# A macaron block's mixer: squares moved to ScalarE, split input weights stored in one batch and loaded in the next

## The chip, the core and the metric

The kernel runs on one core of a Trainium2 chip. The core has TensorE (PE, matmuls into PSUM), VectorE (DVE), ScalarE (ACT, activation functions), GpSimd (POOL) and SyncE (SP, which issues all DMAs here); 16 DMA engines move data between HBM and SBUF. The engines run their own instruction streams and meet at semaphores only. The metric is device time in microseconds (us), lower is better.

## What is computed

Six stages work on x of 2 x 512 x 256 floats (batch x sequence x width), each added to x: a quantized feed-forward, linear attention, the same feed-forward, a ternary feed-forward, a state-space mixer, and the ternary feed-forward once more. The change touches the mixer alone:

```python
zxbcdt = hidden_states @ W_in
z = zxbcdt[..., :D_INNER]                                  # D_INNER = 4096
xbc = zxbcdt[..., D_INNER:D_INNER + CONV_DIM]
dt = zxbcdt[..., D_INNER + CONV_DIM:]
xbc = _causal_conv1d(xbc, conv_w, conv_b)                  # 4 taps, then silu
...
y = _ssd(x, dt, A, Bm, Cm, CHUNK)                          # 64 heads of 64, chunks of 128
y = y + D[None, None, :, None] * x
yg = y * _silu(z)
rms = jax.lax.rsqrt(jnp.mean(ygr * ygr, axis=-1, keepdims=True) + EPS)
yn = (ygr * rms).reshape(Bsz, S, D_INNER) * norm_w
return yn @ W_out
```

The sum of the squares of yg over all 4096 inner columns is needed for each position, and every column of x and z comes from a matmul with W_in.

## The kernel before

The mixer cuts the 4096 inner columns into 32 tiles of 128 (CT), each two heads. A tile of one batch is a unit: 128 partitions by 512 positions. Two units, A and B, make a turn; 16 turns (PAIR) are batch 0 and 16 are batch 1, numbered 0 to 31 here. It is a software pipeline of two steps: turn g does the front half of its own units A and B and the back half of the units of turn g-1, which are called a_ and b_ (`front` and `back` are their batches). Each engine runs its own `step` function in an order written out by hand, with semaphores m_... counted by unit. Turns 1 to 14 and 18 to 30 are loops (`turns`, lines 918 to 930), the others are written out.

Front half of unit u, with the line of each instruction: TensorE's project_x and project_z (L1182, six matmuls of 128x512 each) multiply the unit's weights with x of the batch. Full precision is had by splitting both into a high and a low part in the fp32r type: weights WH and WL (they lie in the buffers HH and HL, and the trace calls them so), x XH and XL. ACT takes the last convolution tap from PSUM (L1312), VectorE adds three taps (L1466), ACT's silu_x (L1337) and silu_z (L1342) apply silu, TensorE turns x (L1209) and ACT copies it out (L1348, keep_turned). For each of the two heads TensorE forms differences (L1201, L1202), ACT their exponentials (L1318), VectorE the products with the masked matrix (L1474), and the six weighted copies of x (L1485, three a unit).

Back half: TensorE's inter (L1218) and intra (L1228), ACT's decays (L1323, exp of the rows of cs), VectorE's decay (L1495), skip (L1502), both (L1508) and gate (L1516, which makes YG), ACT's scale_out of the output weights (L1330), TensorE's product (L1237). POOL then squares YG into YQ (L1427) and adds YQ to the sums YA of the batch (L1429).

The weights of unit u come from in_w_zx into WZX, 256 KB, two buffers in turn (L945). ACT's keep_high (L1304) rounds them into WH, POOL's keep_low (L1409) forms WL = WZX - WH, both a turn ahead of their use, and both in each batch again, since SBUF holds two units only.

SP issues, in each turn: load_zx(0); load_cse(0) and load_cse(1) (L988), each two rows of cs_rows broadcast to 64 partitions, after the decays of a_ and b_; load_zx(1); the small loads for differences (L950, L951); load_wo(0) and load_wo(1) (L993). ACT switches its function table twice a turn with a warm activation of one column (L1371 silu, L1380 exp).

Of the kernel before, what the change touches and what calls it, by code (L numbers as in the profile page):

```python
# [14 lines left out]
fp32 = mybir.dt.float32  # L15
# [43 lines left out]
def ds(a, n):  # L59
    return bass.ds(a, n)  # L60
# [30 lines left out]
def macaron(nc, a, stages=6):  # L91
    ctx = ExitStack()
    with ctx:
# [37 lines left out]
        csd = nc.dram_tensor("cs_rows", [SH, TOK], fp32, kind="Internal").ap()  # L131

        csm = nc.dram_tensor("cs_split", [BATCH, 2, CT, 2, SEQ], fp32, kind="Internal").ap()
        csn = nc.dram_tensor("csj_split", [BATCH, 2 * CHUNKS, CT, 2, P], fp32, kind="Internal").ap()
# [99 lines left out]
        YG = ma.take(2, SEQ)  # L234
        YQ = ma.take(SEQ)
        YA = ma.take(2, SEQ)
# [621 lines left out]
        def att_sync(sp):  # L858
# [20 lines left out]
            "tensor": ["m_x", "m_z", "m_xt", "m_pi", "m_py", "m_out"],  # L879
            "scalar": ["m_cv", "m_xs", "m_sz", "m_e", "m_wos", "m_wh", "m_xk"],  # L880
            "vector": ["m_c1", "m_c2", "m_conv", "m_t1", "m_t2", "m_t3", "m_yg", "m_xw"],
            "pool": ["m_sq", "m_ya", "m_wl"],
            "sync": [],
# [51 lines left out]
        def mix_sync(sp):  # L935
# [38 lines left out]
            def step(t, front, back, more=True, opening=False):  # L974
                if front is None:
                    return
                b = front

                def next_zx(par):
                    sp.wait_ge(sem("m_wl"), t.at(par))  # L980
                    if isinstance(t.g, int):
                        load_zx(par, (2 * t.g + 2 + par) % UNITS)
                    else:
                        load_zx(par, t.tile(b, 2 + par))

                def load_cse(par):
                    sp.wait_ge(sem("m_e"), t.at(par - 2))
                    sp.dma_start(CSE[:, par, :], csd[ds(t.value(4, 2 * par - 2 * b * UNITS), 2), b * SEQ:(b + 1) * SEQ]  # L988
                                 .unsqueeze(1).broadcast_to([2, SP, SEQ])).then_inc(sem(f"cse_loaded{par}"), 16)

                def load_wo(par):
                    sp.wait_ge(sem("m_wos"), t.at(par - 2))
                    sp.dma_start(WO[:, par, :],  # L993
                                 a["w_out"][ds(t.tile(b, par), 1), :, :].squeeze(0)).then_inc(sem(f"wo_loaded{par}"), 16)

                if more:
                    next_zx(0)
                load_cse(0)
                load_cse(1)
                if more:  # L1000
                    next_zx(1)
                    sp.wait_ge(sem("m_d"), t.head(B, 1))
                    if isinstance(t.g, int):
                        after = t.g + 1
                        load_differences(after // PAIR, 2 * (after % PAIR))
                    else:
                        load_differences(b, t.tile(b, 2))
                load_wo(0)
                load_wo(1)

            turns(sp, step, lambda b: None)
# [159 lines left out]
        def mix_tensor(pe):  # L1171
# [3 lines left out]
            def step(t, front, back, more=True, opening=False):  # L1175
# [11 lines left out]
                def project_x(u):  # L1187
                    pe.wait_ge(sem("m_wl"), t.at(u))
                    pe.wait_ge(sem("m_conv"), t.at(u - 1))
                    project(u % 2, BX, P).then_inc(sem("m_x"), 1)  # L1190
# [100 lines left out]
        def mix_scalar(act):  # L1291
# [7 lines left out]
            def step(t, front, back, more=True, opening=False):  # L1299
                def keep_high(u):  # L1300

                    act.wait_ge(sem(f"zx_loaded{u % 2}"), t.loads(u // 2))
                    act.wait_ge(sem("m_z"), t.at(u - 2))
                    act.activation(WH[:, u % 2, :, :], WZX[:, u % 2, :, :], ACT.Copy).then_inc(sem("m_wh"), 1)  # L1304

# [38 lines left out]
                def keep_turned(u):  # L1344
# [3 lines left out]
                    act.activation(XTK[:, u, :], ps[:, BXT, :], ACT.Copy).then_inc(sem("m_xk"), 1)  # L1348

                fr, bk = front is not None, back is not None  # L1350
                if fr:
# [12 lines left out]
                if bk:  # L1364
                    scale_out(a_)
                    scale_out(b_)
                if not fr:
                    return
                if more:
                    keep_high(A + 2)  # L1370
# [6 lines left out]
                keep_turned(B)  # L1377
                if more:
                    keep_high(B + 2)
                act.activation(warm[:, 1:2], ones[:, 0:1], ACT.Exp)  # L1380

            turns(act, step, lambda b: None)

        def mix_pool(pool):
# [38 lines left out]
            def step(t, front, back, more=True, opening=False):  # L1423
                def add_squares(u):
                    pool.wait_ge(sem("m_yg"), t.at(u))
                    pool.wait_ge(sem("m_ya"), t.at(u - 1))
                    pool.tensor_tensor(YQ, YG[:, u % 2, :], YG[:, u % 2, :], ALU.mult).then_inc(sem("m_sq"), 1)  # L1427
                    pool.wait_ge(sem("m_sq"), t.at(u))
                    pool.tensor_tensor(YA[:, back, :], YA[:, back, :], YQ, ALU.add).then_inc(sem("m_ya"), 1)  # L1429

                if opening:
                    close(0)
                if back is not None:
                    add_squares(a_)
                if more:
                    keep_low(t, A + 2)
                if back is not None:
                    add_squares(b_)
                if more:
                    keep_low(t, B + 2)  # L1440
# [344 lines left out]
```

## Time and profile before

| | |
|---|---|
| median of 3 runs | 1136.58 us (1135.85 to 1138.73) |
| profiled execution | 1135.94 us |
| its span, first to last instruction | 1133.9 us |
| busy: DVE, PE, ACT, POOL | 926.9, 840.8, 585.6, 476.7 us |
| bytes moved by DMA | 56.32 MB, mean 50 GB/s |
| L1427, POOL's squares | 64, 77.5 us |
| L1429, POOL's additions | 64, 93.9 us |
| L1409, POOL's keep_low | 64, 85.5 us |

Times in the profile count from the span's first instruction. The mixer runs from about 390 to 1060 us, its turns from about 447 us. A busy time is the union of an engine's instructions; PE's is modelled, and a timeline row can stand for several instructions in a row (x6). In brackets stands how long an engine was idle before a row and what ended that. Most small tiles lie in one SBUF tensor, which the trace names arena.

### The profile page before, as it was taken

Reading aid. Unit: us, or ns where it says so; the run is one execution under the profiler, and the core shown is the slowest. Engines: PE = TensorE matmul, PEld = TensorE weight load, DVE = VectorE, ACT = ScalarE, POOL = GpSimd, SP = SyncE. Lnnn points to the kernel's source line nnn. Section 1 sums busy time; section 2 is a strip of 40 time slices with the busy share of each in tenths; the row PEclk is TensorE's granted clock in tenths of the full one; section 3 lists DMA queues with packets and bytes.
Section 4 is the critical chain, followed back from the end, with each engine's and each line's share of the span. In section 5 each row is a group of like instructions: output and inputs, shape, how many; then the busy total and the mean of one; then the engine's idle time right before and its main releaser. Section 6 shows DMA issues by size and latency. Waiting matters only on the chain. (4 is left out here: it accounts for less than half of the span.)

```text
span 1133.9 us, 17595 instructions
## 1 busy us (share of the span) xinstructions
PE 840.8 (74%) x4916; PEld 663.0 (58%) x4952; DVE 926.9 (82%) x1324; ACT 585.6 (52%) x960; POOL 476.7 (42%) x384
## 2 busy tenths in 40 slices
PE   4743312316859673899999999998999999999695
PEld 3632211215658543677777777777777777777585
DVE  5978998917975555799999999998999999999654
ACT  3522211103436254667676767676767676767173
POOL 2424366342436521234343434353434343434364
PEclk9966555558969876999999999999999999999898
DMA  5010001011000102212121212121212121311001
GB/s 181 1 47 0 10 0 28 9 28 56 0 1 1 37 1 73 78 55 89 54 89 54 88 58 84 56 88 54 89 55 87 60 82 54 88 54 61 1 1 37
DMA packets 53724, 56.32 MB, mean 50 GB/s; under 512 B 20480, under 2 KB 35584, under 8 KB 53568
## 3 DMA queue, kind: packets, MB, share of 16 engines
q1 hardware_dynamic: 53696, 55.98, 16.2%
q8 instruction: 14, 0.23, 0.1%
q14 instruction: 14, 0.11, 0.0%
HBM read 52.56 MB, written 3.41 MB: 49 GB/s over the span
## 5 line engine op out<-in xcount | busy, mean ns | idle before, releaser
L1427 POOL TENSOR_TENSOR arena<-arena 128x512 f32<-128x512 f32 x64 | 77.5, 1211 | 334.5 <-DVE arena L1516 334.5
L1466 DVE SCALAR_TENSOR_TENSOR arena<-ps,arena 128x511 f32<-128x511 f32 (+2 forms) x192 | 143.2, 746 | 48.3 <-ACT arena L1312 37.1
L1485 DVE TENSOR_TENSOR arena<-arena 128x384 f32<-128x384 f32 (+2 forms) x192 | 155.1, 873 | 3.9 <-ACT arena L1348 3.1
L1182 PE MATMUL ps<-XH,HH 128*128 128x512 f32 x256 | 112.8, 440 | 23.4 <-DVE arena L1466 19.8
L1474 DVE TENSOR_TENSOR arena<-arena 128x512 f32<-128x512 f32 x128 | 126.0, 985 | 0.5 <-PE ps L1228 0.5
L1237 PE MATMUL ps<-arena 128*128 128x256 f32 x512 | 124.4, 385 | 1.3 <-DVE arena L1516 1.3
L1409 POOL TENSOR_TENSOR HL<-arena,HH 128x512 fp32r<-128x512 f32 x64 | 85.5, 1337 | 54.5 <-ACT HH L1295 39.8
L419 PE MATMUL ps<-XH,ring 128*128 128x512 f32 x224 | 90.1, 402 | 17.2 <-DVE arena L513 14.4
L1312 ACT ACTIVATE arena<-ps,arena 128x512 f32<-128x512 f32 x64 | 49.9, 779 | 101.5 <-PE ps L1182 99.4
L1237 PEld LDWEIGHTS ps<-arena 128*128 128x128 f32 x512 | 91.7, 189 | 17.6 <-issue 5.3
L1182 PE MATMUL ps<-XL,HH 128*128 128x512 f32 x256 | 101.3, 396 | 0.0
L1182 PE MATMUL ps<-XH,HL 128*128 128x512 f32 x256 | 100.9, 394 | 0.0
L1218 PEld LDWEIGHTS ps<-arena 128*128 128x128 f32 x768 | 95.5, 191 | 5.4 <-DVE arena L1485 1.0
L1218 PE MATMUL ps<-arena 128*128 128x128 f32 x768 | 96.1, 275 | 0.6 <-DVE arena L1485 0.6
L1429 POOL TENSOR_TENSOR arena<-arena 128x512 f32<-128x512 f32 x64 | 93.9, 1467 | 5.0
L1318 ACT ACTIVATE arena<-ps 128x512 f32<-128x512 f32 x128 | 76.0, 594 | 35.7 <-PE ps L1202 35.6
L419 PE MATMUL ps<-XL,ring 128*128 128x512 f32 x224 | 88.6, 395 | 0.0
L1202 PE MATMUL ps<-DM,ring 128*128 128x512 f32 x128 | 74.8, 584 | 0.3 <-ACT arena L1318 0.3
L1182 PEld LDWEIGHTS ps<-XH,HH 128*128 128x128 f32 x256 | 48.5, 189 | 39.5 <-issue 30.5
L1228 PE MATMUL ps<-arena 128*64 128x128 f32 x1024 | 70.6, 279 | 0.9 <-DVE ssq L1450 0.9
L352 POOL CAST ring<-W 128x512 fp32r (+5 forms) x56 | 33.9, 625 | 77.2 <-PE ps L431 52.2
L431 PE MATMUL ps<-ring,HH 128*128 128x256 f32 x224 | 58.3, 295 | 9.5 <-DVE HL L520 9.5
(212 smaller groups left out, 1972.9 us busy)
## 6 DMA issues: line engine op xcount, KB each, us to landing
arena<-in_w_zx SPq DMA_DIRECT2D x64, 256.0 KB, 5.8
arena<-cs_rows SPq DMA_DIRECT2D x64, 256.0 KB
arena<-in_w_out SPq DMA_DIRECT2D x64, 128.0 KB, 7.3
W<-in_w SPq DMA_DIRECT2D x1, 2304.0 KB, 10.4
arena<-in_w_gu SPq DMA_DIRECT2D x1, 1536.0 KB, 15.7
X<-in_x SPq DMA_DIRECT2D x1, 1024.0 KB, 5.9
attention_rows<-arena SPq DMA_DIRECT2D x8, 128.0 KB, 3.4
arena<-attention_rows SPq DMA_DIRECT2D x2, 512.0 KB, 3.8
```

The costliest lines, as they stand in the source:

```text
L419: mm = pe.matmul(ps[:, 4 + 2 * n + g, :], ring[:, par, (2 * g + k) * P:(2 * g + k + 1) * P], part[:, k, n * HALF:(n + 1) * HALF], start=(k ...
L1182: mm = pe.matmul(ps[:, bank, :], w[:, par, k, col:col + P], x[:, k, front * SEQ:(front + 1) * SEQ], start=(n == 1), stop=(n == 3 * DK))
L1202: pe.matmul(ps[:, BD_, :], DS[:, u, h, :], DM[:, u, h, :], start=False, stop=True).then_inc(sem("m_d"), 1)
L1218: mm = pe.matmul(ps[:, BPI, (dst - 1) * P:dst * P], XW[:, u % 2, n, :], GO[:, back, n, :], start=(n == parts[0]), stop=(n == parts[-1]))
L1237: mm = pe.matmul(ps[:, BO0 + c // 2, (c % 2) * DIM:(c % 2 + 1) * DIM], YG[:, u % 2, c * P:(c + 1) * P], WOS[:, u % 2, :], start=False, sto ...
L1318: act.activation(EX[:, u, h, :], ps[:, BD_, :], ACT.Exp).then_inc(sem("m_ex"), 1)
L1409: pool.tensor_tensor(WL[:, u % 2, :, :], WZX[:, u % 2, :, :], WH[:, u % 2, :, :].bitcast(fp32), ALU.subtract).then_inc(sem("m_wl"), 1)
L1427: pool.tensor_tensor(YQ, YG[:, u % 2, :], YG[:, u % 2, :], ALU.mult).then_inc(sem("m_sq"), 1)
L1429: pool.tensor_tensor(YA[:, back, :], YA[:, back, :], YQ, ALU.add).then_inc(sem("m_ya"), 1)
L1466: dve.scalar_tensor_tensor(CV[:, u, s:SEQ], ps[:, BX, 0:SEQ - s], CVP[:, ds(t.tile(front, u), 1), TAPS - 1 - s:TAPS - s].squeeze(1), CV[:, ...
L1474: dve.tensor_tensor(MM[:, u, h, :], EX[:, u, h, :], GM[:, front * CHUNKS:(front + 1) * CHUNKS, :].rearrange("p c i -> p (c i)"), ALU.mult) ...
L1485: ins = dve.tensor_tensor(XW[:, u, lo:lo + n, :].rearrange("p c (h e) -> p c h e", h=2), blocks(XTK[:, u, 0:n * P]), D6[:, front, lo:lo + ...
```

## The change

Squares: YQ gets a second buffer. POOL's multiplication goes; ACT squares YG into YQ with ACT.Square, for a_ behind scale_out(b_), for b_ at the end of the turn's silu part. POOL's addition waits for m_sq, which ACT now counts.

Weights: a DRAM tensor w_split holds WH and WL of all 32 tiles. In batch 0 SP stores WH and WL of each unit (four stores of 256 KB a turn, all counting on w_stored), and keep_high of the next units waits until the stores of its turn, of both units, have landed. In batch 1 keep_high, keep_low and the loads of in_w_zx are left out; SP loads WH and WL of the next turn's units straight into HH and HL once project_z of the present unit is done, and project_x waits for these loads.

```diff
+        wsp = nc.dram_tensor("w_split", [2, CT, P, DK, 2 * P], fp32, kind="Internal").ap()
...
-                def next_zx(par):
+                ends = isinstance(t.g, int) and t.g == PAIR - 1
+                def first_pass(par):
                     sp.wait_ge(sem("m_wl"), t.at(par))
-                    if isinstance(t.g, int):
-                        load_zx(par, (2 * t.g + 2 + par) % UNITS)
-                    else:
-                        load_zx(par, t.tile(b, 2 + par))
+                    for part, split in ((WH, 0), (WL, 1)):
+                        sp.dma_start(wsp[split, ds(t.tile(0, par), 1), :, :, :].squeeze(0),
+                                     part[:, par, :, :].bitcast(fp32)).then_inc(sem("w_stored"), 16)
+                    if not ends:
+                        load_zx(par, t.tile(0, 2 + par))
+                def second_pass(par):
+                    sp.wait_ge(sem("m_z"), t.at(par))
+                    sp.wait_ge(sem("w_stored"), 64 * PAIR)
+                    for part, split in ((WH, 0), (WL, 1)):
+                        sp.dma_start(part[:, par, :, :].bitcast(fp32),
+                                     wsp[split, ds(par if ends else t.tile(1, 2 + par), 1), :, :, :].squeeze(0)
+                                     ).then_inc(sem(f"zx_loaded{par}"), 16)
...
-                if more:
-                    next_zx(0)
+                if b == 0:
+                    first_pass(0)
                 load_cse(0)
                 load_cse(1)
+                if b == 0:
+                    first_pass(1)
                 if more:
-                    next_zx(1)
                     sp.wait_ge(sem("m_d"), t.head(B, 1))
...
+                again = more and (b == 1 or ends)
+                if again:
+                    second_pass(0)
                 load_wo(0)
                 load_wo(1)
+                if again:
+                    second_pass(1)
...
                 def project_x(u):
-                    pe.wait_ge(sem("m_wl"), t.at(u))
+                    if front == 0:
+                        pe.wait_ge(sem("m_wl"), t.at(u))
+                    else:
+                        pe.wait_ge(sem(f"zx_loaded{u}"), t.value(32, 32 - 16 * PAIR))
...
                     act.wait_ge(sem("m_z"), t.at(u - 2))
+                    act.wait_ge(sem("w_stored"), t.value(64, 64))
                     act.activation(WH[:, u % 2, :, :], WZX[:, u % 2, :, :], ACT.Copy).then_inc(sem("m_wh"), 1)
...
+                def squares(u):
+                    act.wait_ge(sem("m_yg"), t.at(u))
+                    act.wait_ge(sem("m_ya"), t.at(u - 2))
+                    act.activation(YQ[:, u % 2, :], YG[:, u % 2, :], ACT.Square).then_inc(sem("m_sq"), 1)
...
-                    pool.wait_ge(sem("m_yg"), t.at(u))
+                    pool.wait_ge(sem("m_sq"), t.at(u))
                     pool.wait_ge(sem("m_ya"), t.at(u - 1))
-                    pool.tensor_tensor(YQ, YG[:, u % 2, :], YG[:, u % 2, :], ALU.mult).then_inc(sem("m_sq"), 1)
-                    pool.wait_ge(sem("m_sq"), t.at(u))
-                    pool.tensor_tensor(YA[:, back, :], YA[:, back, :], YQ, ALU.add).then_inc(sem("m_ya"), 1)
+                    pool.tensor_tensor(YA[:, back, :], YA[:, back, :], YQ[:, u % 2, :], ALU.add).then_inc(sem("m_ya"), 1)
```

keep_high and keep_low are called with `more and front == 0` and not in turn 15.

SyncE, one turn of the loop of batch 0, before: from the second load of cs_rows on.

```order
L988 ISA [waits m_e]
L988 DMA arena<-cs_rows 128x1x512
L980 REGISTER_ALU
L945 ISA [waits m_wl]
L945 DMA arena<-in_w_zx 128x512
L1002 REGISTER_ALU
L950 ISA [waits m_d]
```

The same place now; w_split<-HH and w_split<-HL are the stores of WH and WL.

```order
L1002 ISA [waits m_e]
L1002 DMA arena<-cs_rows 128x1x512
L984 REGISTER_ALU
L986 ISA [waits m_wl]
L986 DMA w_split<-HH 128x512
L986 ISA
L986 DMA w_split<-HL 128x512
L946 ISA
L946 DMA arena<-in_w_zx 128x512
L1017 REGISTER_ALU
L951 ISA [waits m_d]
```

Two stores of unit B now stand between the second load of cs_rows and the load of in_w_zx, on the one queue.

ScalarE, one turn of the loop of batch 0, before: from the second scale_out to silu_x.

```order
L1330 ISA [waits wo_loaded1,m_out]
L1330 ACTIVATE arena<-arena 128x256
L1302 REGISTER_ALU
L1304 ACTIVATE HH<-arena 128x512 [waits m_z,zx_loaded0]
L1371 ACT_TABLE_LOAD
L1371 ACTIVATE warm<-ones 128x1
L1337 ACTIVATE arena<-arena 128x512 [waits m_t2,m_conv]
```

The same place now; L1377 is the square of a_.

```order
L1354 ISA [waits wo_loaded1,m_out]
L1354 ACTIVATE arena<-arena 128x256
L1377 ACTIVATE arena<-arena 128x512 [waits m_ya,m_yg]
L1325 REGISTER_ALU
L1327 ISA [waits m_z,zx_loaded0]
L1328 ACTIVATE HH<-arena 128x512 [waits w_stored]
L1402 ACT_TABLE_LOAD
L1402 ACTIVATE warm<-ones 128x1
L1361 ACTIVATE arena<-arena 128x512 [waits m_t2,m_conv]
```

A square stands ahead of keep_high, keep_high has one more semaphore to wait for, and no table load was added.

SyncE, one turn of the loop of batch 1, now: from the last small load to the first load of output weights.

```order
L952 DMA ring<-csj_split 8x512
L993 REGISTER_ALU
L996 ISA [waits w_stored,m_z]
L996 DMA HH<-w_split 128x512
L996 ISA
L996 DMA HL<-w_split 128x512
L1007 ISA [waits m_wos]
L1007 DMA arena<-in_w_out 128x256
```

These loads stand where no load of weights stood before; the loads of in_w_zx of this batch are gone.

## Rows read from the trace of the kernel before

**Rows 1.** The page: busy us, share of the span and instructions of each engine

```profile
PE 840.8 (74%) x4916; PEld 663.0 (58%) x4952; DVE 926.9 (82%) x1324; ACT 585.6 (52%) x960; POOL 476.7 (42%) x384
```

**Rows 2.** One line, L1312, at four turns: ns min/median/max, first and last start us

```profile
L1312 ACT ACTIVATE arena<-ps,arena x1: 763/763/763, 466.2 to 466.2; 128x512 f32<-128x512 f32 x1
...
L1312 ACT ACTIVATE arena<-ps,arena x1: 777/777/777, 729.9 to 729.9; 128x512 f32<-128x512 f32 x1
...
L1312 ACT ACTIVATE arena<-ps,arena x1: 777/777/777, 748.0 to 748.0; 128x512 f32<-128x512 f32 x1
...
L1312 ACT ACTIVATE arena<-ps,arena x1: 780/780/780, 766.0 to 766.0; 128x512 f32<-128x512 f32 x1
```

**Rows 3.** Timeline of VectorE in one turn: start us, us, engine, line, operation, forms

```profile
885.85 0.68 DVE L1474 TENSOR_TENSOR arena<-arena 128x512 f32<-128x512 f32 x1
...
891.51 1.10 DVE L1474 TENSOR_TENSOR arena<-arena 128x512 f32<-128x512 f32 x1
...
894.03 0.74 DVE L1502 SCALAR_TENSOR_TENSOR arena<-arena,ps 128x512 f32<-128x512 f32 x1
...
896.11 4.94 DVE L1485 TENSOR_TENSOR arena<-arena 128x384 f32<-128x384 f32 x6
```

**Rows 4.** Timeline of GpSimd in the same turn

```profile
890.46 1.60 POOL L1429 TENSOR_TENSOR arena<-arena 128x512 f32<-128x512 f32 x1
```

**Rows 5.** Timeline of SyncE (DMA issues) in the same turn

```profile
883.30 1.95 SPq L988 DMA_DIRECT2D arena<-cs_rows  x2
885.52 1.62 SPq L945 DMA_DIRECT2D arena<-in_w_zx  x1
...
893.73 0.35 SPq L945 DMA_DIRECT2D arena<-in_w_zx  x1
```

**Rows 6.** Stretch behind the L988 loads: window, span, busy per engine, PEclk, DMA share, GB/s

```profile
884.60:888.40 3.80, 3.44 (x16) 2.51 (x16) 2.89 (x6) 1.27 (x2) 0.00 (x0) 1.00 0.13 50
```

**Rows 7.** Line L945: landing of its load issued at 885.5, then at 893.7

```profile
DMA to landing us min/median/max: 11.3/11.3/11.3
...
DMA to landing us min/median/max: 4.9/4.9/4.9
```

**Rows 8.** Timeline of ScalarE in the same turn

```profile
882.47 0.63 ACT L1323 ACTIVATE arena<-arena 128x512 f32<-128x512 f32 x1
...
890.31 0.61 ACT L1304 ACTIVATE HH<-arena 128x512 fp32r<-128x512 f32 x1
890.94 1.28 ACT L1371 ACT_TABLE_LOAD   x1
...
892.86 0.58 ACT L1342 ACTIVATE arena<-ps 128x512 f32<-128x512 f32 x1
...
897.28 0.62 ACT L1304 ACTIVATE HH<-arena 128x512 fp32r<-128x512 f32 x1
...
900.22 0.78 ACT L1312 ACTIVATE arena<-ps,arena 128x512 f32<-128x512 f32 x1 [0.81 <-PE ps L1182]
...
901.38 0.63 ACT L1323 ACTIVATE arena<-arena 128x512 f32<-128x512 f32 x1
```

**Rows 9.** Timeline of TensorE in the same turn

```profile
893.49 0.50 PE L1182 MATMUL ps<-XH,HH 128*128 128x512 f32 x1
...
894.75 0.39 PE L1182 MATMUL ps<-XL,HH 128*128 128x512 f32 x1
896.12 0.63 PE L1209 MATMUL ps<-ident,arena 128*128 128x128 f32 x4 [0.98 <-ACT arena L1348]
```

**Rows 10.** The page, DMA issues: KB each, median us from issue to landing

```profile
arena<-in_w_bc SPq DMA_DIRECT2D x1, 256.0 KB, 2.3
cs_rows<-arena SPq DMA_DIRECT2D x1, 256.0 KB, 3.1
```

**Rows 11.** Stretches around a gap of TensorE after the mixer, columns as rows 6

```profile
1061.00:1068.60 7.60, 0.00 (x0) 0.00 (x0) 6.06 (x25) 0.00 (x0) 2.38 (x3) 0.55 0.00 0
1068.60:1072.00 3.40, 3.37 (x13) 2.30 (x14) 3.33 (x7) 1.02 (x1) 3.34 (x6) 0.51 0.00 0
```

More of the change, by code:

```diff
@@ L234, in macaron @@
         YG = ma.take(2, SEQ)
-        YQ = ma.take(SEQ)
+        YQ = ma.take(2, SEQ)
         YA = ma.take(2, SEQ)
@@ L879, in macaron @@
             "tensor": ["m_x", "m_z", "m_xt", "m_pi", "m_py", "m_out"],
-            "scalar": ["m_cv", "m_xs", "m_sz", "m_e", "m_wos", "m_wh", "m_xk"],
+            "scalar": ["m_cv", "m_xs", "m_sz", "m_e", "m_wos", "m_wh", "m_xk", "m_sq"],
             "vector": ["m_c1", "m_c2", "m_conv", "m_t1", "m_t2", "m_t3", "m_yg", "m_xw"],
-            "pool": ["m_sq", "m_ya", "m_wl"],
+            "pool": ["m_ya", "m_wl"],
             "sync": [],
@@ L1366, in step @@
                     scale_out(b_)
+                    squares(a_)
                 if not fr:
+                    squares(b_)
                     return
-                if more:
+                if more and front == 0 and not (isinstance(t.g, int) and t.g == PAIR - 1):
                     keep_high(A + 2)
@@ L1377, in step @@
                 keep_turned(B)
-                if more:
+                if more and front == 0 and not (isinstance(t.g, int) and t.g == PAIR - 1):
                     keep_high(B + 2)
+                if bk:
+                    squares(b_)
                 act.activation(warm[:, 1:2], ones[:, 0:1], ACT.Exp)
@@ L1434, in step @@
                     add_squares(a_)
-                if more:
+                splits = more and front == 0 and not (isinstance(t.g, int) and t.g == PAIR - 1)
+                if splits:
                     keep_low(t, A + 2)
@@ L1438, in step @@
                     add_squares(b_)
-                if more:
+                if splits:
                     keep_low(t, B + 2)
```

## The prediction, made before the result was known

> **What bounds the kernel now.** I read the page first. VectorE (DVE) is busy 82% of the span and no other engine is above 74% [rows 1]. The long middle part, the mixer, is 32 turns. The starts of a turn's first L1312 give its length: (729.9 - 466.2) / 14 = 18.84 us in the first batch, and 18.1 us for turn 15, which is written out and has no loop around it [rows 2]. So one turn is what has to be understood, and I laid the timelines of all engines over the turn that begins at 882 us.
>
> Two things in it carry this prediction.
>
> First, VectorE loses time to GpSimd (POOL). The product L1474 (128x512, both operands in SBUF) takes 0.68 us at 885.85, with POOL idle, and 1.10 us at 891.51, when POOL's L1429 runs from 890.46 to 892.06 [rows 3, 4]. It ends 0.55 us after POOL does: it stood still until POOL was done. The six L1485 products from 896.11 take 4.94 us under three POOL instructions [rows 3]. That is what the first half of the change goes at.
>
> Second, the DMA queue. SP issues the two loads of cs_rows (L988) at 883.30, and 1.3 us later the profile shows 50 GB/s at a share of 0.13, which is two of the 16 DMA engines, and so until 888.4 [rows 5, 6]. The load of in_w_zx issued behind them at 885.52 lands 11.3 us later, at 896.8; the one issued at 893.73, when they are through, lands in 4.9 us [rows 5, 7]. So what is issued behind the cs_rows loads is complete only 896.8 - 883.3 = 13.5 us after the first of them was issued. Nobody minds now: the weights landing at 896.8 are read by the second L1304 at 897.28 [rows 8].
>
> The Trainium skill says why it is two engines (DMA: Bandwidth & Descriptors, section on why a DMA increments its semaphore by 16 and not by 1): a copy is spread over the largest number up to 16 that divides the slowest dimension of both sides, and always over the lowest-numbered engines. The cs_rows source has an outer dimension of 2. By that rule a store of 128 partitions uses all 16, the two loaded ones among them, and ends behind them; the trace agrees for loads (0.13 and 11.3 us), and shows no store in that place.
>
> **The change, part by part.**
>
> *Squares on ACT.* A square is an ACTIVATE 128x512 in SBUF, as L1323 is: 0.63 us, about 0.5 when others follow [rows 8]. The order of ACT shows no further table load. 64 POOL squares of 1.0 to 1.4 us go. What is late next? The loop that sets the turn runs: skip (L1502) of the second back unit ends at 894.77, then ACT's silu_x and keep_turned, PE turns the unit at 896.12, multiplies out, projects, and ACT's next L1312 starts at 900.22 [rows 3, 8, 9]. The L1485 products run beside that and end when it does, so their delay is not additive. On the loop lie only the three L1474 products of the second half, 0.42 us each. In the first batch POOL's addition and keep_low still run at 891 to 893.5, moved onto the same two products: gain 0 to 0.4 us a turn. In the second batch keep_low is gone as well and one product stays blocked: 0.5 us a turn (0.4 to 0.8).
>
> *The new wait of keep_high (the term that decides).* In the first batch ACT's first keep_high of turn g waits for w_stored 64(g+1), that is for all four stores of the same turn. Those of unit B are issued by SP right behind the two cs_rows loads. The first store takes the place of the in_w_zx load: 13.5 us after the first cs_rows issue. The second adds another 256 KB, 0.6 us. A store ends a little later than a load: 3.1 us against 2.3 for 256 KB with nothing queued [rows 10]. So complete at 14.1 to 14.9; I take 14.5, between both. From 883.3 that is 897.8, and keep_high starts at 897.9 in place of 890.31 (the square before it is long done): 7.6 us later [rows 5, 8]. Queued behind it on ACT: the Silu table load, silu_x, silu_z and all the rest of the turn; PE waits for silu_x, VectorE for keep_turned.
>
> *What the turn then costs.* From keep_high's start, with rows' durations: 0.63 to the table load, 1.92 from there to silu_z, 0.58 for it, 0.05 to PE's project_z(B), 1.5 for that (893.49 to 894.98), then at once turn_x(B), which in the old turn had to wait until 896.12, and from there 4.10 to L1312 (900.22 - 896.12) [rows 8, 9]. Sum 8.8 us. In the old turn it was 900.22 - 890.31 = 9.9, so 1.1 us are won back. But PE has nothing to do between product(a_) and silu_x, so it is then idle for about 7 us in each turn. Where PE was idle for 7.6 us, after 1061.0, the granted clock averaged 0.55, and in the next 3.4 us of dense work it was 0.51, that is 1.2 of 2.4 GHz, before it rose [rows 11]. Half speed over 3.4 us loses 1.7 us, and just there PE is the one waited for. Cost of a turn: 7.6 - 1.1 + 1.7 = 8.2 us, 27.1 us instead of 18.9.
>
> Nothing hides this: once keep_high waits for the stores, the stores for the cs_rows loads and these for `decays` on ACT (SP's wait on m_e), it is a closed loop of 0.2 + 14.5 + 0.1 + 8.8 + 1.7 + 1.8 (L1312 to the end of decays, 900.22 to 902.01) = 27.1 us, the same [rows 8]. The wait stands in turns 0 to 14: 15 x 8.2 = 123 us.
>
> *The changeover.* In turn 15 SP waits for all stores (again 1.8 + 0.2 + 14.5 = 16.5 us after L1312), then issues two loads, 0.4 us apart, that land in 2.3 to 4.9 us [rows 7, 10]: project_x(A) at about 20, the next L1312 1.9 later at 22.0, against 18.1 now: 3.9 us.
>
> *Second batch.* keep_high, keep_low and the in_w_zx loads go; HH and HL are loaded, 512 KB a unit. Those of unit A are issued at about 890.3 and end behind the cs_rows loads and the small ones. Now 256 KB (zx), the small ones, 256 KB (wo) and 256 KB (zx) are through at 893.73 + 4.9 = 898.6 [rows 5, 7]; after the change there are 256 KB less ahead, so 898.0. PE wants them at 898.3, now; by the relief above at 897.8. So the queue leaves 0.2 of the 0.5 us: 18.7 a turn, 13 turns, -2.6 us (-6 to +4). Turn 16, written out and 18.0 us now [rows 2], is held to 18.7: +0.7.
>
> *The end.* Square on ACT and one POOL addition in place of two POOL instructions: 0.3 us less. The stores and longer loads double what the DMA engines move, at a share of about 0.2; they cost only through the waits named.
>
> Sum: 123 + 3.9 - 2.6 + 0.7 - 0.3 = +124.7 us on the profiled execution, 1135.94 us (0.6 us below the median of 1136.58 of the runs), so 1260.6: 1261 us, 11% slower.
>
> **The rivals.**
>
> *The stall without the clock's fall.* PE is fed by matmuls up to the gap and the fall may miss many turns. Then 15 x 1.7 = 25 us less: 1235 us. Against it: the gap here is nearly as long as the one of 7.6 us [rows 11].
>
> *The stores overtake (faster).* If stores do not queue behind the cs_rows loads, or run on other engines, four of them end 3 to 4 us after their issue at about 885.5, before ACT's keep_high at 890.8, and there is no stall. The point from which it decides is a landing of at most 5.3 us for unit B's stores. What stays is the relief: 0 to 0.4 us in 15 turns, 0.2 in 13, 0.3 at the end, some 6 us: 1130 us. For it: no store is seen behind cs_rows. Against it: in_w_zx, in_w_out and all else issued there are late alike, and the path is the same queue.
> The Trainium skill has a rule that speaks for a gain (SBUF — State Buffer, section on the two separate sides): VectorE with two SBUF inputs and GpSimd take a shared port pair as an exclusive lock, the loser blocks fully. The trace agrees (0.68 against 1.10 us). By that rule alone one would expect this rival's time.
>
> *A deeper jam.* Two stores more in front of zx, small loads and wo, on engines that carry 12.5 us of cs_rows a turn: if the queue's stores run slower than loads by more than 0.8 us each, or SP is held at issue (in_w_zx took 1.62 us to issue behind cs_rows [rows 5]), a turn gets 3 us longer still: 15 x 3 = 45, about 1306 us.
>
> **How the numbers follow.** Stall with the clock's fall 0.66, stall without it 0.14, deeper jam 0.09, stores overtake 0.11 (0.08 of it faster by more than 0.3%, 0.03 within). About 0.3% is what a measurement of this kernel can tell from no change. The range takes in the first two: down to 1235 less 0.4 x 15 for a store that ends at 14.1 and the best second batch, 1225; up to 1261 plus 0.4 x 15 for 14.9, the worst second batch and a clock that stays low twice as long in most turns (1.7 x 15 = 25), 1297. I round to 1222 and 1300. Faster 0.08, same 0.03, slower 0.89.
>
> **What the profile after would show.** L1312 (now L1336) starts 27 us apart in turns 1 to 15 and 18.7 in turns 18 to 30. ACT's first HH<-arena (L1328) in each turn of the first batch has an idle time of 7 us ahead of it, ended by a DMA into w_split; these stores land about 12 us after their issue. PE's granted clock falls below 1.00 in the first batch. L1485 takes less than 4.94 us for six. PE's project_x in the second batch waits 0 to 0.5 us for a DMA from w_split. It would be wrong if the stores behind cs_rows land in 5 us, or if ACT has slack that I do not see.

## The result, and the profile after

The changed kernel takes 1269.97 us (median of 4 runs, 1263.87 to 1272.52) against 1137.65 us (4 runs, 1135.85 to 1139.49): ratio 1.1155, 95% interval 1.111 to 1.120, slower by 11.6%. The profiled execution took 1263.87 us, the fastest of the four, with a span of 1262.1 us; 1261 was forecast.

The page of the kernel after, its first part, and the groups of GpSimd's additions, of the L1485 products (now L1517) and of keep_high (now L1328):

```profile
PE 883.2 (70%) x4952; PEld 694.0 (55%) x4952; DVE 847.8 (67%) x1324; ACT 603.7 (48%) x992; POOL 344.4 (27%) x288
...
PEclk9965665589796778888888888889999999999898
...
L1460 POOL TENSOR_TENSOR arena<-arena 128x512 f32<-128x512 f32 x64 | 82.6, 1290 | 511.7 <-ACT arena L1377 511.7
...
L1517 DVE TENSOR_TENSOR arena<-arena 128x384 f32<-128x384 f32 (+2 forms) x192 | 89.9, 523 | 139.1 <-ACT arena L1372 137.8
...
L1328 ACT ACTIVATE HH<-arena 128x512 fp32r<-128x512 f32 x30 | 18.8, 626 | 99.1 <-DMA w_split<-HL 99.1
```

Against [rows 1], POOL is busy 132 us less and VectorE 79 us less, and the kernel is 128 us longer. The last row is the wait behind that: 15 of the 30 keep_highs wait for a DMA, 99.1 us in all.

ScalarE's L1336 is the line that was L1312. Its first start in turns 1, 15, 18 and 31, from which a turn's length is read:

```profile
L1336 ACT ACTIVATE arena<-ps,arena x1: 762/762/762, 472.1 to 472.1; 128x512 f32<-128x512 f32 x1
...
L1336 ACT ACTIVATE arena<-ps,arena x1: 777/777/777, 852.6 to 852.6; 128x512 f32<-128x512 f32 x1
...
L1336 ACT ACTIVATE arena<-ps,arena x1: 778/778/778, 913.0 to 913.0; 128x512 f32<-128x512 f32 x1
...
L1336 ACT ACTIVATE arena<-ps,arena x1: 777/777/777, 1162.1 to 1162.1; 128x512 f32<-128x512 f32 x1
```

[rows 2] has turns 1 and 15 of the kernel before; these are its turns 18 and 31:

```profile
L1312 ACT ACTIVATE arena<-ps,arena x1: 778/778/778, 786.8 to 786.8; 128x512 f32<-128x512 f32 x1
...
L1312 ACT ACTIVATE arena<-ps,arena x1: 780/780/780, 1032.3 to 1032.3; 128x512 f32<-128x512 f32 x1
```

Turns 1 to 14 take (852.6 - 472.1) / 14 = 27.2 us, turns 18 to 30 (1162.1 - 913.0) / 13 = 19.2 us; before they took 18.84 and (1032.3 - 786.8) / 13 = 18.89.

One turn of the first batch, timelines of SyncE, ScalarE and TensorE; they answer to [rows 5, 8, 9]:

```profile
609.32 1.95 SPq L1002 DMA_DIRECT2D arena<-cs_rows  x2
611.53 2.03 SPq L986 DMA_DIRECT2D w_split<-HH  x1
613.75 0.37 SPq L986 DMA_DIRECT2D w_split<-HL  x1
```

```profile
616.33 0.62 ACT L1377 ACTIVATE arena<-arena 128x512 f32<-128x512 f32 x1
624.05 0.63 ACT L1328 ACTIVATE HH<-arena 128x512 fp32r<-128x512 f32 x1 [7.10 <-DMA w_split<-HL]
...
626.62 0.58 ACT L1366 ACTIVATE arena<-ps 128x512 f32<-128x512 f32 x1
```

```profile
617.22 2.00 PE L1260 MATMUL ps<-arena 128*128 128x256 f32 x8
626.77 1.11 PE L1232 MATMUL ps<-ident,arena 128*128 128x128 f32 x4 [7.55 <-ACT arena L1361]
627.53 0.77 PE L1202 MATMUL ps<-XH,HH 128*128 128x512 f32 x1
...
629.81 0.63 PE L1202 MATMUL ps<-XL,HH 128*128 128x512 f32 x1
630.24 1.00 PE L1232 MATMUL ps<-ident,arena 128*128 128x128 f32 x4
```

The landing of that second store of unit B (issued at 613.75), and two stretches of the same turn (columns as rows 6):

```profile
DMA to landing us min/median/max: 10.3/10.3/10.3
```

```profile
624.30:631.00 6.70, 4.23 (x14) 3.54 (x15) 1.09 (x3) 4.50 (x8) 1.09 (x1) 0.50 0.37 124
603.80:624.20 20.40, 14.77 (x99) 11.53 (x98) 13.27 (x21) 9.35 (x17) 3.61 (x3) 1.00 0.23 76
```

ScalarE is through with the square at 616.95 and then stands for 7.1 us, until the store issued at 613.75 has landed at 624.05, 14.7 us after the first cs_rows load. TensorE stands for 7.55 us. The clock is granted at 0.50 (1.2 GHz) from 624.3 to 631.0 and in full around it, and project_z(B) takes 2.7 us (627.53 to 630.24) where it took 1.5.

How the two stores land says which part of them is late. Each store raises w_stored by 16, one at a time. In this turn's trace w_stored rises 14 times by 615.3 us, 14 times more by 615.9, and the last four times at 623.2, 623.4, 623.9 and 624.0. So 14 of the 16 parts of each store had landed by 615.9, 2.2 us after the second store's issue, and the other two of each came 7 to 8 us later. That fits two busy DMA engines, and not a queue that is slow as a whole.

### The profile page after: what moved, and what is told of

The parts are those of the page before. It is cut to its first block and busy times, and to the rows that moved or that the text cites. A ratio compares the mean times of both kernels' runs of the same rounds, so it can differ in the third digit from the quotient of the medians.

```text
span 1262.1 us, 17866 instructions
## 1 busy us (share of the span) xinstructions
PE 883.2 (70%) x4952; PEld 694.0 (55%) x4952; DVE 847.8 (67%) x1324; ACT 603.7 (48%) x992; POOL 344.4 (27%) x288
## 5 line engine op out<-in xcount | busy, mean ns | idle before, releaser
L1460 POOL TENSOR_TENSOR arena<-arena 128x512 f32<-128x512 f32 x64 | 82.6, 1290 | 511.7 <-ACT arena L1377 511.7
L1517 DVE TENSOR_TENSOR arena<-arena 128x384 f32<-128x384 f32 (+2 forms) x192 | 89.9, 523 | 139.1 <-ACT arena L1372 137.8
L1202 PE MATMUL ps<-XH,HH 128*128 128x512 f32 x256 | 120.3, 470 | 26.6 <-DVE arena L1498 17.4
L1232 PE MATMUL ps<-ident,arena 128*128 128x128 f32 x256 | 53.3, 345 | 122.0 <-ACT arena L1361 108.3
L1232 PEld LDWEIGHTS ps<-ident,arena 128*128 128x128 f32 x256 | 38.1, 178 | 142.9 <-ACT arena L1361 137.9
L1506 DVE TENSOR_TENSOR arena<-arena 128x512 f32<-128x512 f32 x128 | 111.7, 873 | 5.8 <-PE ps L1251 3.3
L1202 PE MATMUL ps<-XL,HH 128*128 128x512 f32 x256 | 108.7, 425 | 0.0
L1202 PE MATMUL ps<-XH,HL 128*128 128x512 f32 x256 | 108.7, 424 | 0.0
L420 PE MATMUL ps<-XH,ring 128*128 128x512 f32 x224 | 91.9, 410 | 15.5 <-DVE arena L514 12.5
L1336 ACT ACTIVATE arena<-ps,arena 128x512 f32<-128x512 f32 x64 | 49.8, 779 | 105.5 <-PE ps L1202 102.2
L1442 POOL TENSOR_TENSOR HL<-arena,HH 128x512 fp32r<-128x512 f32 x32 | 35.1, 1097 | 148.4 <-ACT HH L1328 108.5
L1328 ACT ACTIVATE HH<-arena 128x512 fp32r<-128x512 f32 x30 | 18.8, 626 | 99.1 <-DMA w_split<-HL 99.1
```

Of the source, the lines that this page charges most:

```text
L420: mm = pe.matmul(ps[:, 4 + 2 * n + g, :], ring[:, par, (2 * g + k) * P:(2 * g + k + 1) * P], part[:, k, n * HALF:(n + 1) * HALF], start=(k ...
L1202: mm = pe.matmul(ps[:, bank, :], w[:, par, k, col:col + P], x[:, k, front * SEQ:(front + 1) * SEQ], start=(n == 1), stop=(n == 3 * DK))
L1232: mm = pe.transpose(ps[:, BXT, c * P:(c + 1) * P], XS[:, u % 2, c * P:(c + 1) * P], ident[:, :])
L1460: pool.tensor_tensor(YA[:, back, :], YA[:, back, :], YQ[:, u % 2, :], ALU.add).then_inc(sem("m_ya"), 1)
L1506: dve.tensor_tensor(MM[:, u, h, :], EX[:, u, h, :], GM[:, front * CHUNKS:(front + 1) * CHUNKS, :].rearrange("p c i -> p (c i)"), ALU.mult) ...
L1517: ins = dve.tensor_tensor(XW[:, u, lo:lo + n, :].rearrange("p c (h e) -> p c h e", h=2), blocks(XTK[:, u, 0:n * P]), D6[:, front, lo:lo + ...
```

## The experiments

Each is an edit of one of the two kernels. "After" is the changed kernel. Turn lengths are from the starts of a turn's last-tap ACTIVATE, as above.

### The two halves apart

*The squares alone*: the kernel before, with squares on ACT and the wait of POOL on m_sq.

> The kernel before with only the first half of the change: squares on ACT, the weights split anew in both batches. Theory (the stall on w_stored is the whole slowdown, the squares alone relieve VectorE a little in front of an unchanged loop): L1474 products of the second half stay blocked by POOL's addition and keep_low, 0 to 0.4 us a turn won, 1123 to 1136 us, ratio 0.99 to 1.00, turns of 18.5 to 18.9 us. Rival (ACT's two more instructions a turn delay silu_x and with it TensorE): 0.5 us a turn lost, 31 turns, 1153 us, ratio 1.014.

Measured: 1142.04 us (10 runs), ratio 1.0037 (1.0025 to 1.0050), turns of 19.08 and 19.11 us. Both expectations miss: no gain, and a loss that is a third of the rival's. VectorE, GpSimd and TensorE in one turn of it (L1481 is the product that was L1474, L1436 the addition, L1418 keep_low, L1473 the first taps, L1228 intra):

```profile
889.45 0.75 DVE L1473 SCALAR_TENSOR_TENSOR arena<-ps,arena 128x511 f32<-128x511 f32 x1 [2.55 <-ACT arena L1312]
```

```profile
897.01 0.68 DVE L1481 TENSOR_TENSOR arena<-arena 128x512 f32<-128x512 f32 x1
897.61 0.74 DVE L1473 SCALAR_TENSOR_TENSOR arena<-ps,arena 128x509 f32<-128x509 f32 x1
898.49 1.51 DVE L1481 TENSOR_TENSOR arena<-arena 128x512 f32<-128x512 f32 x1
...
900.39 1.11 DVE L1481 TENSOR_TENSOR arena<-arena 128x512 f32<-128x512 f32 x1
```

```profile
898.18 1.27 POOL L1436 TENSOR_TENSOR arena<-arena 128x512 f32<-128x512 f32 x1 [9.06 <-ACT arena L1353]
899.41 1.54 POOL L1418 TENSOR_TENSOR HL<-arena,HH 128x512 fp32r<-128x512 f32 x1
```

```profile
897.34 1.10 PE L1228 MATMUL ps<-arena 128*64 128x128 f32 x16
```

The first product is free now (0.68 us). The second is held for 0.83 us, since POOL's addition, released by ACT's square, starts just ahead of it; the third for 0.42 as before, by keep_low. That is as much as the three times 0.42 us of before. And of what the free first product won, 0.2 us is lost at once: the second product also waits for TensorE's intra (L1228, m_py), which ends at 897.34 + 1.10 = 898.44, and starts at 898.49, 0.2 us after the taps before it made room. In the kernel before, where VectorE came later, intra was through in time. So the turn is 0.2 us longer. The six products of the turn's end are free, and VectorE idles 2.55 us before its next taps: the relief fell where nobody waits.

*The weights alone*: after, with the squares back on POOL.

> The changed kernel with the squares back on POOL: only the stores and loads of the split weights. Theory: the stall alone makes the time, 1255 to 1275 us, turns of 27 us in the first batch. Rival (squares and stores add up): clearly under 1230 us.

Measured: 1269.5 us (one run), turns of 27.15 and 19.3 us. The stores and loads make the whole slowdown.

### What the stall hangs on

*Stores first*, the same bytes in another order on the one queue:

```diff
                 if b == 0:
                     first_pass(0)
+                    first_pass(1)
                 load_cse(0)
                 load_cse(1)
-                if b == 0:
-                    first_pass(1)
```

> The changed kernel, but SP issues the stores of unit B ahead of the two loads of cs_rows and not behind them; the same bytes, the same waits. Theory (the stores queue behind cs_rows on two DMA engines): they land some 3 us after their issue, ACT's keep_high waits for nothing, turns of the first batch go from 27.2 to 18.5 to 18.9 us, PE's clock stays at 1.00; 15 x 8.4 = 126 us and the 3 us of the changeover fall away: 1263.9 - 129 = 1135 us (1128 to 1142). Rival (it is the amount: 17 MB of stores more on DMA engines that are short of time): turns stay above 24 us, over 1220 us.

Measured: 1145.51 us (4 runs), ratio 1.0075 (1.0053 to 1.0097), 3.5 us above the expected range. The stores land in 2.6 us (median), no keep_high waits for a DMA, turns of the first batch take 19.07 us and not 18.5 to 18.9. The stores' place costs 8 us a turn; their amount costs nothing that shows, as 19.07 is what the squares alone give (19.08). The profiled execution (1143.07 us) is 8 us above the expected 1135: turns 0 to 14 give back 120 us and not 126, and about half of that is the 0.2 us a turn of the squares; turn 15 gives back 1.9 us of the 3, and turn 0 begins 2.2 us later than in after, of which the cause was not looked for.

*Each unit its own counter*: keep_high(A) waits for A's stores, keep_high(B) for B's. The main line of the edit (the stores count on the two semaphores in the same way):

```diff
-                    act.wait_ge(sem("w_stored"), t.value(64, 64))
+                    act.wait_ge(sem(("w_stored", "csd_stored")[u % 2]), t.value(32, 32 + 16 * (u % 2)))
```

> The changed kernel with two counters for the stores, one for each unit, so that keep_high of A waits only for A's stores, issued ahead of cs_rows, and keep_high of B for B's. The stores stay where they are. Theory: A's wait is met; B's stores land 14.5 us after the first cs_rows load, 897.8 on the clock of the turn I read, where keep_high(B) would start at 897.3 to 897.8: 0 to 0.6 us a turn. 18.8 to 19.4 us a turn, the changeover keeps its 3 us: 1138 to 1150 us. Rival (amount of stores): as in the run with the stores first, over 1220 us.

Measured: 1152.93 us (4 runs), ratio 1.0116 (1.0084 to 1.0148), turns of 19.65 us: time and turn both lie just above what was expected. What waits is keep_high(B), and not for its stores, which I had named, but for the load of in_w_zx behind them:

```profile
L1328 ACT ACTIVATE HH<-arena x30: 614/626/633, 458.5 to 740.3; 128x512 fp32r<-128x512 f32 x30
its engine sat idle before it (us, times) until:
  DMA arena<-in_w_zx: 11.7, 14
```

*cs_rows over all engines*: after, with each load of two rows cut into two loads of one row (decays then waits for a count of 32 instead of 16, not shown).

```diff
-                    sp.dma_start(CSE[:, par, :], csd[ds(t.value(4, 2 * par - 2 * b * UNITS), 2), b * SEQ:(b + 1) * SEQ]
-                                 .unsqueeze(1).broadcast_to([2, SP, SEQ])).then_inc(sem(f"cse_loaded{par}"), 16)
+                    for h in range(2):
+                        sp.dma_start(CSE[h * SP:(h + 1) * SP, par, :],
+                                     csd[ds(t.value(4, 2 * par + h - 2 * b * UNITS), 1), b * SEQ:(b + 1) * SEQ]
+                                     .broadcast_to([SP, SEQ])).then_inc(sem(f"cse_loaded{par}"), 16)
```

> The changed kernel, but each load of cs_rows is two loads of one row each to 64 partitions, same bytes, with 64 as the outer dimension on both sides. Theory (two DMA engines carry cs_rows and all else ends behind them): the loads spread over all 16 engines, stores behind them land in 3 to 5 us, keep_high waits 0 to 0.5 us, the second batch is no longer held by the loads of HH and HL: turns of 19.1 to 19.6 us in the first batch, 18.4 to 18.9 in the second; 1130 to 1145 us. Rival (the queue, not two engines, is slow: stores are late whatever stands ahead): over 1200 us.

Measured: 1133.82 us (8 runs), ratio 0.9964 (0.9951 to 0.9978), turns of 19.07 and 18.60 us. The page's DMA part:

```profile
arena<-cs_rows SPq DMA_DIRECT2D x128, 128.0 KB, 2.9
...
w_split<-HH SPq DMA_DIRECT2D x32, 256.0 KB, 2.4
w_split<-HL SPq DMA_DIRECT2D x32, 256.0 KB, 2.7
```

A stretch of it in which only cs_rows is under way, columns as rows 6; SP issues the four loads from 601.64, and the first store behind them at 604.47:

```profile
602.90:604.40 1.50, 1.10 (x5) 0.96 (x6) 1.50 (x4) 0.00 (x0) 0.00 (x0) 1.00 0.47 167
```

With the stores still behind cs_rows they land in under 3 us, and the kernel is 136 us faster than after. So it is neither the queue nor its order as such: it is that two engines carry cs_rows, at 50 GB/s [rows 6], and everything behind them has a share there. By the rule of the Trainium skill cited in the prediction (DMA: Bandwidth & Descriptors, section on why a DMA increments its semaphore by 16 and not by 1), a copy with an outer dimension of 64 on both sides is spread over 16 engines. The trace agrees: a DMA share of 0.47 and 167 GB/s, where it was 0.13 and 50.

*The same on the kernel before*, as a control:

> The kernel before with nothing changed but the loads of cs_rows over 16 engines (two loads of one row each). Theory (before the change nobody waits for what lands late behind cs_rows, so the queue costs nothing; the gain of the version with squares, stored weights and spread loads over before comes from POOL's missing work in the second batch): same as before, 1134 to 1139 us, ratio 0.998 to 1.002, turns of 18.85 and 18.90 us. Rival (spreading is itself what wins): turns of 18.6 and less in both batches, 1128 us.

Measured: 1137.38 us (12 runs), ratio 1.0005 (0.9994 to 1.0016), turns of 18.85 and 18.88 us. Nobody waited there.

### The clock's share

After, with 28 matmuls on zeros ahead of turn_x(A)'s wait in turns 1 to 15:

```diff
                 def turn_x(u):
-                    pe.wait_ge(sem("m_xs"), t.at(u))
                     pe.wait_ge(sem("m_xk"), t.at(u - 1))
+                    if u == A and front == 0 and back == 0:
+                        for _ in range(28):
+                            pe.matmul(ps[:, BXT, :], zerob[:, 0:P], zerob[:, :], start=True, stop=True)
+                    pe.wait_ge(sem("m_xs"), t.at(u))
```

> The changed kernel with 28 matmuls on zeros (128x512, bf16, some 6 us) on TensorE ahead of turn_x(A)'s wait for silu_x in turns 1 to 15, into the PSUM bank that turn_x then overwrites. They fill most of the gap of 7.8 us in which PE waits. Theory (part of the 27.2 us turn is PE at half clock behind the gap, 1.7 us): granted clock near 1.00 in the first batch, turns of 25.5 us, 1263.9 - 25 = 1239 us (1230 to 1248). Rival (the half clock lies beside other waits): the clock rises and the time stays at 1260 or more.

Measured: 1238.58 us (one run), 25.05 us a turn in the first batch. The same stretch of this kernel and of after:

```profile
466.00:852.00 386.00, 358.17 (x2152) 253.28 (x2152) 221.68 (x369) 215.64 (x375) 71.00 (x60) 0.99 0.27 95
```

```profile
466.00:852.00 386.00, 274.76 (x1584) 218.38 (x1584) 204.29 (x342) 199.66 (x341) 65.87 (x56) 0.87 0.26 87
```

More work, and 2.1 us less a turn. The clock is not at 0.50 anywhere in turns 1 to 14 of it; in after it is there for 6.8 us in each of them. What that clock costs can be read from a keep_high's start to the next turn's first last-tap ACTIVATE. In a turn of this kernel:

```profile
616.76 0.63 ACT L1331 ACTIVATE HH<-arena 128x512 fp32r<-128x512 f32 x1 [6.67 <-DMA w_split<-HL]
...
625.52 0.78 ACT L1339 ACTIVATE arena<-ps,arena 128x512 f32<-128x512 f32 x1 [0.23 <-issue]
```

In after, behind the keep_high of 624.05:

```profile
L1336 ACT ACTIVATE arena<-ps,arena x1: 778/778/778, 634.7 to 634.7; 128x512 f32<-128x512 f32 x1
```

That is 8.76 us against 10.7; over turns 1 to 14 the means are 8.75 and 10.76. So 2.0 us of a turn's 8.3 are the clock, and some 6.3 the wait itself. The kernel as a whole is 25 us shorter than after's profiled execution, less than 14 times 2.1, as its turn 15 takes 23.0 us instead of 21.05 and its turn 0 begins 2.3 us later.

### What POOL holds up, and a faster version

*Additions on one column*, with the squares alone. The kernel leaves out the sums of squares but for that column, so its output is wrong; only its time is of use:

> The kernel with squares on ACT alone, and POOL's additions done on one column of 512 only, so the sums of squares are left out but for one column; what is measured is the time without POOL's two additions a turn. Theory (the addition, started at 898.2 in that run, stops the L1481 product at 898.5 for 0.8 us on the loop that sets the turn, which is why the squares on ACT bring nothing): turns of 18.1 to 18.5 us instead of 19.1, 31 x 0.8 = 25 us less than 1142: 1117 us (1112 to 1126). Rival (ACT's square ahead of silu_x is what costs): turns stay at 19.0 or more, over 1137 us.

Measured: 1121.58 us (4 runs), ratio 0.9856 (0.9840 to 0.9873), turns of 18.39 and 18.43 us. The product that was held 0.83 us takes 0.69, with the square still on ACT:

```profile
902.64 0.69 DVE L1481 TENSOR_TENSOR arena<-arena 128x512 f32<-128x512 f32 x1
```

ACT's square is not what costs.

*Additions on one column, cs_rows spread, after otherwise*: next to no POOL work in the second batch, and the sums are left out as above.

> The changed kernel with cs_rows over 16 engines and POOL's additions on one column of 512 (the sums of squares are left out but for that column), so POOL has nothing to do in the second batch. Theory (without POOL the three L1506 products of the loop take 0.68 us each, skip comes 1.3 us earlier and TensorE is next): second batch 17.7 to 18.1 us a turn, first batch 18.3 as without the additions alone; 1122 - 13 x 0.4 = 1117 us (1108 to 1120). Rival (something other than POOL's lock holds the second batch at 18.4 to 18.6): its turns stay at 18.4 or more, 1121 us or more.

Measured: 1108.08 us (4 runs), ratio 0.9748 (0.9722 to 0.9775), second batch 17.79 us a turn, first 18.28. Without POOL, TensorE comes next: from 780 to 1000 us its one wait in the profile is for VectorE's taps, 6.8 us in 12 turns, or 0.6 us of a turn's 17.8.

*A first faster version*: stores first, spread cs_rows, squares on POOL in the first batch and on ACT in the second, and there a_'s addition behind skip(b_).

> A version meant to be faster than both: cs_rows over 16 engines, stores of both units ahead of cs_rows, squares on POOL in the first batch as before and on ACT in the second, and in the second POOL adds a_'s squares only once VectorE has done skip(b_), so no POOL work falls on the products of the loop. Theory: first batch 18.8 to 18.9 us a turn, second 17.8 to 18.2 (skip(b_) 1.26 us earlier, then TensorE is next): 14 x 0.9 = 13 us less than before, 1124 us (1118 to 1130), ratio 0.989. Rival (the deferred additions stop the six products and the next taps instead): 18.9 or more in the second batch, ratio 1.00 or above.

Measured: 1126.11 us (4 runs), ratio 0.9894 (0.9877 to 0.9910), turns of 18.85 and 18.43 us. The second batch misses 17.8 to 18.2. GpSimd and VectorE in a turn of it:

```profile
983.80 1.66 POOL L1468 TENSOR_TENSOR arena<-arena 128x512 f32<-128x512 f32 x1 [13.16 <-DVE arena L1542]
```

```profile
984.35 1.66 DVE L1556 TENSOR_TENSOR arena<-arena 128x512 f32<-128x512 f32 x1
```

The addition now holds gate(b_) (L1556, 1.66 us instead of 0.69), and TensorE's product(b_) needs that.

*The addition behind gate(b_)*:

```diff
-                        pool.wait_ge(sem("m_t2"), t.at(b_))
+                        pool.wait_ge(sem("m_yg"), t.at(b_))
```

> As the best version so far, but POOL adds a_'s squares in the second batch only once VectorE has done gate(b_), not skip(b_). In that version the addition at 983.8 stopped gate(b_) at 984.35 for 1 us, and TensorE's product(b_) waits for gate(b_). Theory (the lock costs only on products of the loop, and gate(b_) is one of them): second batch 17.8 to 18.1 us a turn instead of 18.43, first batch unchanged at 18.85; 1126 - 13 x 0.45 = 1120 us (1116 to 1124), ratio 0.985. Rival (the additions now stop the L1525 products so long that the next taps are late): 18.4 and more.

Measured: 1118.20 us (5 runs), ratio 0.9824 (0.9808 to 0.9840), second batch 17.80 us a turn.

*The same in both batches*, squares on ACT throughout, POOL's keep_low(A+2) ahead of both additions:

> Squares on ACT in both batches, stores ahead of cs_rows, cs_rows over 16 engines, and in both batches POOL does keep_low(A+2) first and a_'s addition only after gate(b_). Theory: in the first batch keep_low alone stops products of the loop, 18.4 to 18.7 us a turn (18.39 with additions of one column); second batch 17.8 to 18.1; 1126 - 14 x 0.3 - 13 x 0.45 = 1116 us (1111 to 1121), ratio 0.981. Rival (three POOL instructions in a row during the L1525 products make VectorE late in the first batch): 18.9 and more there, 1121 us or more.

Measured: 1111.04 us (5 runs), ratio 0.9769 (0.9751 to 0.9787), turns of 18.31 and 17.79 us: faster than before by 2.3%, and than after by 12.5%. In its second batch VectorE's products of the loop take 0.68 us, the six products wait, and it still idles before the next taps:

```profile
967.54 0.68 DVE L1508 TENSOR_TENSOR arena<-arena 128x512 f32<-128x512 f32 x1
...
970.24 4.30 DVE L1519 TENSOR_TENSOR arena<-arena 128x384 f32<-128x384 f32 x6
975.29 2.54 DVE L1500 SCALAR_TENSOR_TENSOR arena<-ps,arena 128x511 f32<-128x511 f32 x3 [0.75 <-ACT arena L1337]
```

## Why the prediction came out as it did

The sum was +124.7 us, the profiled executions differ by 127.9. By its steps (the measured column from the spans, which differ by 128.2):

| step | forecast | measured |
|---|---|---|
| turns 0 to 14 | 15 x 8.2 = 123 | 6.6 + 14 x 8.34 = 123.4 |
| turn 15, changeover | +3.9 | 21.05 - 18.09 = +3.0 |
| turns 16 and 17 | +0.7 | +1.5 - 0.9 = +0.6 |
| turns 18 to 30 | -2.6 | 13 x (19.16 - 18.89) = +3.5 |
| ahead of turn 0, behind turn 31 | -0.3 | -0.7 - 1.6 = -2.3 |

**The stall** is shown as forecast, in its place, its cause and its size. In the turn shown the stores complete 14.7 us after the first cs_rows load, and from keep_high to the next L1336 it is 10.7 us; over turns 1 to 14 the means are 14.46 us to keep_high's start (14.6 forecast) and 10.76 (8.8 + 1.7 forecast). Reordering the queue and spreading the loads each take it away alone. Only the sign "about 12 us after their issue" was off: the last store lands 10.3 us after its own, since SP was held 2.03 us at the store before it.

**The clock** was undersized. The 8.8 us of work at full clock are met (8.75 in the run with matmuls in the gap), but the low clock costs 2.0 us a turn and not 1.7. I took it to last for 3.4 us of work; in the turn shown it is at 0.50 for 4.2 us after TensorE has work again (626.77 to 631.0). That the turn still came out at 27.2 for 27.1 is because the stores were 0.1 us earlier than I took them. In the size that is a small piece of luck; the mechanism is shown.

**The second batch** is the step that failed, in both of its terms: -2.6 us were forecast (-6 to +4 at the widest) and +3.5 came. I forecast a relief of 0.5 us a turn, of which the queue would leave 0.2. The mechanisms are there, their sizes were wrong. One turn after (SyncE, then TensorE, then landings of the two loads of unit A):

```profile
1030.16 1.95 SPq L1002 DMA_DIRECT2D arena<-cs_rows  x2
...
1038.09 0.36 SPq L996 DMA_DIRECT2D HL<-w_split  x1
```

```profile
1045.16 0.49 PE L1202 MATMUL ps<-XH,HH 128*128 128x512 f32 x1
```

```profile
DMA to landing us min/median/max: 4.0/5.4/6.9
```

The load of WL lands at 1038.09 + 6.9 = 1045.0, 14.8 us after the first cs_rows load (14.7 forecast), project_x starts at 1045.16, and L1336 follows 2.0 us later (1.9). That is 19.0 us for this turn, one of the quicker ones. In others the load lands later still, and TensorE stands and waits for it, as here five turns earlier:

```profile
949.72 0.49 PE L1202 MATMUL ps<-XH,HH 128*128 128x512 f32 x1 [0.46 <-DMA HL<-w_split]
```

Over turns 18 to 30 the landing comes 14.8 to 15.5 us after the first cs_rows load, 15.1 in the mean, and the mean turn is 19.16 us. With the loads spread it falls to 18.60. So the queue costs 0.56 us a turn and not 0.3, and the relief is 18.89 - 18.60 = 0.29 us and not 0.5. VectorE and GpSimd in the turn shown tell why:

```profile
1038.11 1.50 DVE L1506 TENSOR_TENSOR arena<-arena 128x512 f32<-128x512 f32 x1
```

```profile
1037.79 1.27 POOL L1460 TENSOR_TENSOR arena<-arena 128x512 f32<-128x512 f32 x1 [10.87 <-ACT arena L1377]
```

One product stays blocked, as forecast, but it takes 1.50 us and not 1.10: the addition now begins 0.3 us ahead of it.

**The relief by the squares** in the first batch was forecast at 0 to 0.4 us and is a loss of 0.2. The step that failed is "moved onto the same two products", the same one as in the second batch: I counted how many products lie beside POOL work, not how long POOL still has to run when they start. In each of the rows shown a blocked product ends 0.55 us after the POOL instruction does, so one that meets its end loses 0.42 us and one that meets its start 0.83. That alone would have made the squares' gain nothing; the loss of 0.2 us is the second product's wait for TensorE's intra. In after itself the stall hides this.

Of the rivals, the one without the clock's fall is refuted (the clock fell in each of turns 0 to 14), and so is the one in which stores overtake; the gain that the lock between VectorE and GpSimd promised did not come in the run with the squares alone either. The deeper jam did not come, although SP was held 2.03 us at the issue of a store (1.62 before): it was waited for by nobody.

The other three timed runs are 0.4 to 0.7% above the profiled one; why is open, as they have no trace. The run with the weights alone, at 1269.5 us, has 27.15 us in the first batch too, but 19.3 us in the second, which suggests that some of that spread lies in how late the loads land.

## What to carry to other kernels

Before a transfer becomes something that an engine waits for, look at what stands ahead of it on the queue and over how many DMA engines that is spread; the broadcast with an outer dimension of 2 made everything behind it late here, and cost nothing until somebody waited. Work taken off GpSimd helps VectorE only if it lies beside products of the chain that sets the turn, and moving a GpSimd instruction by half a microsecond can cost what removing another one brings: place it behind the last product that others wait for. A wait put on a slow counter in one place can be paid twice, as idle time and as half clock on the engine behind it.

## What the runs showed of the hardware that was not expected

- GpSimd and VectorE: a 128x512 product with both operands in SBUF takes 0.68 us alone, 1.10 when it meets the last 0.55 us of a GpSimd instruction, 1.51 when a GpSimd instruction begins 0.3 us ahead of it, and 1.66 in gate(b_), where the addition begins 0.55 us ahead and takes 1.66 us itself. Each time it ends 0.55 us after the GpSimd instruction. In the fastest version the six products take 4.30 us beside GpSimd, and VectorE still idles 0.75 us behind them.
- TensorE's granted clock fell to 0.50 in each of turns 0 to 14. In the turn shown TensorE ended its work at 619.2, the clock fell at 624.2, the work came back at 626.77 and the full clock at 631.0. 28 matmuls on zeros, 6 us of work that nobody needs, made the kernel 25 us faster than the profiled execution of after (one run).
- The parts of one store can land 8 us apart: 14 of 16 came at once, and the two that lay behind cs_rows held the semaphore.
- With cs_rows on all engines, each of its loads lands in 2.9 us, and the kernel that moves 81 MB (56 before) is no slower than before: 1133.82 us.
